# A routed two-layer network in one kernel: its last stage written out, with each group's preparation spread over two groups

## The chip, the cores and the metric

The kernel runs on one core of a Trainium2 chip. The metric is the device time of one execution in microseconds.

## What is computed

x is 128 x 32 rows of 256 numbers, T = 4096 tokens. Two layers follow each other, each a conditioning step and a mixture of experts. The last stage, which the change touches, is the second layer with a residual:

```
H   = x1 W^T + (x1 A_b^T) B_b^T * s_b          # per-batch LoRA adapter, chosen by itok
z   = H gate_w^T;  top 2 of 8;  shares = softmax of the top 2 over the tokens of a batch (axis 1)
for both slots:  up   = H w_up^T   + 2 * LoRA of the chosen expert (rank 16)
                 gate = H w_gate^T + 2 * LoRA of the chosen expert
                 c    = silu(gate) * up * share
mix = c0 + c1;  out = mix w_down^T + LoRA down of both slots + x1
```

x1 is the first layer's output plus its input; each token's row of it is the sum of two gathered expert rows, weighted by their shares. The hidden width is 704, cut into six chunks of 128 (the last has 64).

## The kernel before, in words

Three stages run one after the other. `phase_1` computes the first conditioning and the routing, `phase_2` the experts of the first layer over gathered rows, `phase_3` the second layer. float32 products are made of three float32r matmuls on a high and a low part (`mm3`, L106 to L108): low times high, high times low, high times high. So each activation is first split: ACT casts the high part, and DVE or POOL subtracts it for the low one.

`phase_3` works on NG = 8 groups of 512 tokens. Every engine has its own program, in an order written out by hand, and they meet at semaphores. A group g is *prepared*:

- POOL gathers the rows of y (`gather`, L1740), DVE adds them weighted to x (`combine`, L1586), SP loads x for it (`load`, L1219) and stores the sum (`store_x1`, L1223).
- PE turns the rows (`turn_x`, L1265); they are split (L1455, L1592); `adapters` multiplies by A, DVE masks (L1599) and splits the result (L1602), `project` makes H, split into yh and yl (L1464, L1606).
- `prepare_c` makes the logits, turns them (L1298), and makes the low-rank half of up; `prepare_ag` that of gate. ACT copies both (`take_ua`, L1474).
- DVE routes in 25 small steps (`route1_steps`, L230 to L253) with an exponential on ACT between them (`route_exp`, L1478). The exponential and the silu each make ACT load a table.
- PE turns the result (`turn`, L1311) and spreads it over the partitions in five matmuls (`spread`, L1322), each emptied by ACT (`take_spread`, L1488).
- DVE masks the low-rank halves (`mask_u`, L1630) in four products, each split (ACT L1494, POOL L1720, the last DVE L1633).

All of this uses the two PSUM banks `pf`, which also hold the output of `down`.

A group t is then *computed* in `body(t)`: for each chunk c PE runs `main(t, c)` (the dense part and slot 0) into one of two pairs of banks `pair`, then `delta(t, c)`, which adds slot 1's difference on top. After each of the two (the events (c, 0) and (c, 1)) ACT applies silu (L1501), DVE multiplies by the other half (L1638, the gate product) and by the share (L1640); after (c, 1) it adds both slots (L1644). ACT and POOL split the results (L1506, L1511, L1720). `accumulate(t, c)` and `down(t, ...)` multiply by the down weights; `down`'s last part, from L1389, adds the down LoRA, and DVE the residual (L1661). `main(t, c)` may overwrite its banks when the gate product of (c - 2, 1) is done: L1329.

In body t the whole preparation of group t + 1 is interleaved, and the gathers and combines of group t + 2. PE and ACT run body 0, a loop over pairs of bodies and body 7 (`over_pairs`); DVE and POOL end the loop earlier (`over_pairs_ahead`, L1195). In a loop, waits compare with a register, and `reach_then` counts that they were passed. A prologue prepares group 0 alone (L1439).

## Time and profile before

| what | us |
|---|---|
| median of 3 runs | 1373.42 |
| lowest, highest | 1370.11, 1383.82 |
| the profiled execution's span | 1373.0 |
| of it the last stage, from the first `turn_x` | 636.6 |

The profiled execution's span is its own time from the first to the last instruction, and lies 0.4 us under the median of the runs. In a line of the profile the names before the arrow are written, those behind it read, without buffer numbers. The idle time of an engine stands with what ended it.

### The profile page before, as it was taken

What the parts mean: (1) busy time and instruction counts of PE and PEld (TensorE: products, weight loads), DVE (VectorE), ACT (ScalarE), POOL (GpSimd) and SP (SyncE); (2) the same over time, 40 slices, a digit from 0 to 9 for tenths busy, and PEclk for the clock granted to TensorE, in tenths of its full rate; (3) what the DMA queues carried; (4) which work ended last, traced back from release to release, by engine and by line L of the source; (5) the groups of instructions that cost most, each with busy time, mean ns of one, the idle gap of its engine ahead of it and who ended that gap; (6) DMA issues with size and microseconds to landing.
All of it is one profiled execution on the core that took longest, in us unless ns stands there. A gap on an engine that the chain in (4) does not pass through costs nothing. (4 is left out here: it accounts for less than half of the span.)

```text
span 1373.0 us, 19807 instructions
## 1 busy us (share of the span) xinstructions
PE 1221.2 (89%) x5842; PEld 968.6 (71%) x5843; DVE 789.2 (57%) x1565; ACT 468.5 (34%) x887; POOL 538.3 (39%) x526
## 2 busy tenths in 40 slices
PE   6999999999999938999993699989798988989897
PEld 5787877878787726878872467767576766767676
DVE  4345345353543655555552577686767677785854
ACT  3332322323223213333330343443434343443522
POOL 0222223232222307556523254554535354552534
PEclk9999999999999958999995799989999999999999
DMA  5000000100000014444433101102010201101000
GB/s 191 24 20 28 24 24 23 43 28 23 23 28 24 5 28 118 128 117 120 118 78 98 62 24 39 54 8 77 16 62 23 69 23 38 54 8 46 0 31 16
DMA packets 52148, 67.44 MB, mean 49 GB/s; under 512 B 5819, under 2 KB 44497, under 8 KB 52049
## 3 DMA queue, kind: packets, MB, share of 16 engines
q1 hardware_dynamic: 45569, 49.00, 11.2%
q0 software_dynamic: 6528, 17.83, 4.7%
q8 instruction: 23, 0.38, 0.1%
q14 instruction: 28, 0.23, 0.1%
HBM read 44.79 MB, written 22.02 MB: 49 GB/s over the span
## 5 line engine op out<-in xcount | busy, mean ns | idle before, releaser
L1720 POOL TENSOR_TENSOR p_cl<-p_s,p_ch 128x512 fp32r<-128x512 f32 x96 | 142.1, 1496 | 247.6 <-ACT p_ch L1506 247.3
L826 POOL TENSOR_TENSOR p_hl<-p_s,p_hh 128x512 fp32r<-128x512 f32 x64 | 84.0, 1313 | 350.9 <-ACT p_hh L584 350.9
L675 DVE TENSOR_TENSOR p_s<-p_s,p_pair 128x512 f32<-128x512 f32 x64 | 43.9, 687 | 151.3 <-ACT p_s L579 150.2
L579 ACT ACTIVATE p_s<-p_pair 128x512 f32<-128x512 f32 x64 | 38.3, 598 | 233.7 <-PE p_pair L108 233.7
L1638 DVE TENSOR_TENSOR p_s<-p_s,p_pair 128x512 f32<-128x512 f32 x96 | 65.8, 685 | 79.8 <-ACT p_s L1501 78.2
L1501 ACT ACTIVATE p_s<-p_pair 128x512 f32<-128x512 f32 x96 | 56.5, 597 | 160.3 <-PE p_pair L108 160.2
L106 PE MATMUL p_pair<-w_xl,w_wh 128*128 128x512 f32 x256 | 102.2, 399 | 0.0
L107 PE MATMUL p_pair<-w_xh,w_wl 128*128 128x512 f32 x256 | 101.3, 396 | 0.0
L108 PE MATMUL p_pair<-w_xh,w_wh 128*128 128x512 f32 x256 | 101.1, 395 | 0.0
L106 PE MATMUL p_pair<-p_yl,w_wh 128*128 128x512 f32 x176 | 74.8, 425 | 26.7 <-DVE p_s L1638 26.2
L1740 POOL DMA_INDIRECT w_xraw<-y,p_places x64 | 67.7, 1058 | 57.9 <-DVE p_xc L1586 39.8
L106 PE MATMUL p_pair<-p_ul,w_wh 128*128 128x512 f32 x192 | 80.3, 418 | 5.1 <-DVE p_ul L1633 5.1
L1506 ACT CAST p_ch<-p_s 128x512 fp32r<-128x512 f32 x96 | 59.5, 620 | 71.7 <-DVE p_s L1640 49.2
L1093 POOL DMA_INDIRECT p_xg<-h,p_tokens x72 | 70.9, 985 | 27.5 <-POOL p_tokens L1089 13.8
L1640 DVE TENSOR_TENSOR p_s<-p_s,p_wv 128x512 f32<-128x512 f32 x96 | 77.6, 808 | 3.3
L107 PE MATMUL p_pair<-p_uh,w_wl 128*128 128x512 f32 x192 | 77.6, 404 | 0.0
L108 PE MATMUL p_pair<-p_uh,w_wh 128*128 128x512 f32 x192 | 77.2, 402 | 0.0
L108 PE MATMUL p_pair<-p_yh,w_wh 128*128 128x512 f32 x176 | 71.2, 405 | 0.0
L107 PE MATMUL p_pair<-p_yh,w_wl 128*128 128x512 f32 x176 | 71.2, 404 | 0.0
L1630 DVE TENSOR_TENSOR p_um<-p_ua,p_mk 128x512 f32<-128x512 f32 x32 | 56.1, 1771 | 19.3 <-POOL p_ul L1720 18.4
L1720 POOL TENSOR_TENSOR p_ml<-p_mx,p_mh 128x512 fp32r<-128x512 f32 (+1 forms) x48 | 61.5, 1281 | 13.9 <-ACT p_mh L1511 13.9
L106 PEld LDWEIGHTS p_pair<-p_yl,w_wh 128*128 128x128 f32 x176 | 34.4, 195 | 43.8 <-DVE p_s L1638 37.3
(317 smaller groups left out, 3407.3 us busy)
## 6 DMA issues: line engine op xcount, KB each, us to landing
y<-p_yb SPq DMA_DIRECT2D x72, 128.0 KB, 1.8
p_stage<-w SPq DMA_DIRECT2D x36, 121.5 KB, 2.5
w_xraw<-xT SPq DMA_DIRECT2D x8, 512.0 KB, 3.7
h<-p_rows SPq DMA_DIRECT2D x8, 512.0 KB, 3.2
p_xc<-x SPq DMA_DIRECT2D x8, 512.0 KB, 4.4
x<-p_xc SPq DMA_DIRECT2D x8, 512.0 KB, 3.0
p_yo<-x SPq DMA_DIRECT2D x8, 512.0 KB, 3.9
out<-p_yo SPq DMA_DIRECT2D x8, 512.0 KB, 3.0
```

The costliest lines, as they stand in the source:

```text
L106: pe.matmul(out, wh, xl, start=start, stop=False, skip_group_check=True)
L107: pe.matmul(out, wl, xh, start=False, stop=False, skip_group_check=True)
L108: return pe.matmul(out, wh, xh, start=False, stop=stop, skip_group_check=True)
L826: nc.gpsimd.tensor_tensor(hl[:, c % RING, :], s[:, c % 2, :], hh[:, c % RING, :], ALU.subtract).then_inc(h_lo, 1)
L1093: nc.gpsimd.indirect_dma_start(xg[:, j, :], None, A["h"], bass.IndirectOffsetOnAxis(ap=tokens[half][:, place:place + 1], axis=0)).then_inc ...
L1501: nc.scalar.activation(s[r(c), c % 2, i, :], up_gate(c)[0], ACT.Silu).then_inc(s_done, 1)
L1506: nc.scalar.copy(ch[r(c), c % 2, i, :], s[r(c), c % 2, i, :]).then_inc(c_hi, 1)
L1630: V.tensor_tensor(um[:, n % 2, :], ua[:, n // 2, :], mk[:, q, n % 2, :], ALU.mult).then_inc(um_done, 1)
L1638: V.tensor_tensor(sv, sv, up_gate(c)[1], ALU.mult).then_inc(m_done, 1)
L1640: V.tensor_tensor(sv, sv, wv[r(c), q, i, :], ALU.mult).then_inc(c_done, 1)
L1720: nc.gpsimd.tensor_tensor(out, a, b, ALU.subtract).then_inc(sem, 1)
L1740: nc.gpsimd.indirect_dma_start(yg[:, b % 2, k, :], None, A["y"], bass.IndirectOffsetOnAxis(ap=places[:, 2 * b + k:2 * b + k + 1], axis=0)) ...
```

## The change

The loops of `phase_3` are gone: every body is written out, waits compare with constants, and the counters of passed waits are dropped. Group t + 2 is now turned, projected and given its logits in body t, while the low-rank halves, routing, spreads and masks of group t + 1 stay there; gathers and combines are for group t + 3. So yh and yl have three buffers, and the prologue prepares groups 0 and 1 (group 1 in `pair` banks, `front(1)`) and combines group 2. `prepare_c` becomes `take_logits`, `down_up` and `turn_logits`, `prepare_ag` becomes `down_gate`, `route_part` becomes `take_logits`, `route_top`, `route_masks` and `route_shares`. Three spreads use the bank `pair[1][1]`. `mask_u` takes its four products in the order 0, 2, 1, 3. `ta` lies in `s` and no longer in `um`. The scratch for the descriptors of indirect DMAs is set to 8192 bytes. Steps keep their names and work where not said otherwise.

```diff
+YR = 3
+SPREADS = (0, 1, 3, 4, 2)
+MASKED = (0, 2, 1, 3)
...
-        yh, yl = m.sb("yh", [P, 2, KD, G], F32R), m.sb("yl", [P, 2, KD, G], F32R)
+        yh, yl = m.sb("yh", [P, YR, KD, G], F32R), m.sb("yl", [P, YR, KD, G], F32R)
...
-        ta = um
+        ta = s[:, (C1 - 1) % 2, :, :]
...
-        logits = pf[:, 1, 0:SUB * 2 * E].rearrange("p (s e) -> p s e", e=2 * E)
-        turned = pf[:, 0, :].bitcast(BF16)[0:NC1, 0:G]
+        pg = [pf[:, j, :] for j in range(2)]
+        turned = pf[:, 1, :].bitcast(BF16)[0:NC1, 0:G]
+        spread_bank = (pg[0], pg[1], pair[1][1][:, :], pair[1][1][:, :], pair[1][1][:, :])
...
+        def front(g):
+            return (pair[0][0][:, :], pair[0][1][:, :]) if g == 1 else (pg[0], pg[1])
+        def logits(g):
+            return front(g)[0][:, 0:SUB * 2 * E].rearrange("p (s e) -> p s e", e=2 * E)
...
+                for g in range(3):
                     if g:
                         load(g)
                     store_x1(g)
+                sp.wait_ge(mask_made, 1)
+                for t in range(NG):
+                    if t:
+                        store(t - 1)
+                        sp.wait_ge(stored, 16 * t)
+                    sp.wait_ge(x1_stored, 16 * (t + 1))
+                    sp.dma_start(yo[:, :, :], x1_v[:, of_group(t), :]).then_inc(res_in, 16)
+                    if t + 3 < NG:
+                        load(t + 3)
+                        store_x1(t + 3)
...
+                def down_up(g):
+                    if 0 < g < NG - 1:
+                        pe.wait_ge(x_lo, g + 2)
...
+                def down_gate(g):
+                    pe.wait_ge(ua_copied, 2 * g + 1)
+                    if 0 < g < NG - 1:
+                        pe.wait_ge(y_lo, g + 2)
...
                 def spread(g, n):
-                    pe.wait_ge(turned_copied, g + 1)
                     if n == 0:
-                        pe.wait_ge(ua_copied, 2 * g + 2)
-                    elif n > 1:
-                        pe.wait_ge(bc_copied, g * N_SEL1 + max(i for i in range(n) if BC[i][1] == BC[n][1]) + 1)
-                    i, bank = BC[n]
-                    pe.matmul(pf[:, bank, :], sel[:, i * P:(i + 1) * P], cT[:, :],
+                        pe.wait_ge(turned_copied, g + 1)
+                        if g < NG - 1:
+                            pe.wait_ge(route, (g + 1) * ROUTE1 + 2)
+                    if n == 2 and g > 0:
+                        pe.wait_ge(m_done, event(g - 1, C1 - 3, 1))
+                    if n > 2:
+                        pe.wait_ge(bc_copied, g * N_SEL1 + n)
+                    i = SPREADS[n]
+                    pe.matmul(spread_bank[n], sel[:, i * P:(i + 1) * P], cT[:, :],
                               start=True, stop=True).then_inc(bc_done, 1)
...
+                    main(t, 0)
+                    if g2:
+                        turn_x(t + 2)
+                    main(t, 1)
                     delta(t, 0)
+                    if g2:
+                        adapters(t + 2)
+                    if g1:
+                        down_up(t + 1)
+                    main(t, 2)
                     delta(t, 1)
                     accumulate(t, 0)
+                    if g2:
+                        project(t + 2)
+                    main(t, 3)
                     delta(t, 2)
                     accumulate(t, 1)
+                    if g2:
+                        take_logits(t + 2)
+                    if g1:
+                        down_gate(t + 1)
+                    main(t, 4)
+                    if g2:
+                        turn_logits(t + 2)
                     delta(t, 3)
+                    if g1:
+                        turn(t + 1)
                     accumulate(t, 2)
+                    main(t, 5)
+                    if g1:
+                        for n in range(3):
+                            spread(t + 1, n)
                     delta(t, 4)
                     accumulate(t, 3)
+                    if g1:
+                        spread(t + 1, 3)
                     delta(t, 5)
+                    if g1:
+                        spread(t + 1, 4)
+                    down(t, 0, 0, 4)
                     accumulate(t, 4)
+                    down(t, 1, 0, 2)
+                    accumulate(t, 5)
+                    down(t, 1, 2, 4)
+                    for c in (4, 5):
+                        for o in range(KD):
+                            down(t, o, c, c + 1)
+                    finish(t)
...
                 turn_x(0)
                 adapters(0)
                 project(0)
+                take_logits(0)
+                down_up(0)
+                turn_x(1)
+                turn_logits(0)
+                down_gate(0)
+                adapters(1)
+                project(1)
                 turn(0)
+                take_logits(1)
+                turn_logits(1)
...
+                    split_c(t, 1, 1)
+                    split_mix(t, 1)
+                    if g1:
+                        route_exp(t + 1)
+                    if g2:
+                        split_y(t + 2)
+                    silu(t, 3, 0)
+                    silu(t, 2, 1)
+                    split_c(t, 3, 0)
+                    split_c(t, 2, 1)
+                    if g2:
+                        take_logits(t + 2)
+                    split_mix(t, 2)
+                    if g1:
+                        take_ua(t + 1, 1)
+                    silu(t, 4, 0)
+                    silu(t, 3, 1)
+                    split_c(t, 4, 0)
+                    if g1:
+                        take_turned(t + 1)
+                    split_c(t, 3, 1)
+                    split_mix(t, 3)
+                    silu(t, 5, 0)
+                    if g1:
+                        take_spread(t + 1, 0)
+                        take_spread(t + 1, 1)
+                    split_c(t, 5, 0)
+                    silu(t, 4, 1)
+                    if g1:
+                        take_spread(t + 1, 2)
+                        split_u(t + 1, 0)
+                    split_c(t, 4, 1)
+                    if g1:
+                        split_u(t + 1, 1)
+                        take_spread(t + 1, 3)
+                    silu(t, 5, 1)
+                    split_mix(t, 4)
+                    if g1:
+                        take_spread(t + 1, 4)
+                    split_c(t, 5, 1)
+                    split_mix(t, 5)
+                    if g1:
+                        split_u(t + 1, 2)
+                        split_u(t + 1, 3)
...
+                def mask_u(g, n):
+                    i = MASKED[n]
+                    dve.wait_ge(ua_copied, 2 * g + i // 2 + 1)
+                    if n == 0:
+                        dve.wait_ge(logits_done, min(g + 2, NG))
+                    dve.wait_ge(bc_copied, g * N_SEL1 + i % 2 + 1)
+                    reach(dve, u_lo, 4 * g + n - 1)
+                    V.tensor_tensor(um[:, n % 2, :], ua[:, i // 2, :], mk[:, g % 2, i % 2, :], ALU.mult).then_inc(um_done, 1)
...
+                    if t:
                         add(t - 1)
+                    hidden(t, 0, 0)
+                    if g2:
+                        split_x(t + 2)
+                    if g1:
+                        route_top(t + 1)
+                    hidden(t, 1, 0)
+                    hidden(t, 0, 1)
+                    if g2:
+                        mask_adapters(t + 2)
+                    if g3:
+                        combine(t + 3, 0)
+                    if g2:
+                        split_adapters(t + 2)
+                    hidden(t, 2, 0)
+                    hidden(t, 1, 1)
+                    if g1:
+                        route_masks(t + 1)
+                    if g2:
+                        split_y(t + 2)
+                    if g3:
+                        combine(t + 3, 1)
+                    hidden(t, 3, 0)
+                    hidden(t, 2, 1)
+                    if g1:
+                        route_shares(t + 1)
+                    if g3:
+                        combine(t + 3, 2)
+                    hidden(t, 4, 0)
+                    gate(t, 3, 1)
+                    if g2:
+                        take_logits(t + 2)
+                    weigh(t, 3, 1)
+                    mix(t, 3)
+                    hidden(t, 5, 0)
+                    if g1:
+                        mask_u(t + 1, 0)
+                        mask_u(t + 1, 1)
+                    hidden(t, 4, 1)
+                    if g3:
+                        combine(t + 3, 3)
+                    hidden(t, 5, 1)
+                    if g1:
+                        mask_u(t + 1, 2)
+                        mask_u(t + 1, 3)
+                    tail(t)
+                    if g1:
+                        split_u(t + 1, 3)
...
+                    g1, g3 = t + 1 < NG, t + 3 < NG
+                    if g3:
+                        gather(t + 3, 0)
+                    split_c(t, 0, 0)
+                    if g3:
+                        gather(t + 3, 1)
+                    split_c(t, 1, 0)
+                    split_c(t, 0, 1)
+                    split_mix(t, 0)
+                    split_c(t, 2, 0)
+                    split_c(t, 1, 1)
+                    split_mix(t, 1)
+                    if g3:
+                        gather(t + 3, 2)
+                    split_c(t, 3, 0)
+                    split_c(t, 2, 1)
+                    split_mix(t, 2)
+                    if g3:
+                        gather(t + 3, 3)
+                    split_c(t, 4, 0)
+                    split_c(t, 3, 1)
+                    split_mix(t, 3)
+                    split_c(t, 5, 0)
+                    if g1:
+                        split_u(t + 1, 0)
+                    split_c(t, 4, 1)
+                    if g1:
+                        split_u(t + 1, 1)
+                    split_mix(t, 4)
+                    split_c(t, 5, 1)
+                    split_mix(t, 5)
+                    if g1:
+                        split_u(t + 1, 2)
...
-    nc = bacc.Bacc("TRN2", target_bir_lowering=False, num_devices=1)
+    nc = bacc.Bacc("TRN2", target_bir_lowering=False, num_devices=1, dynamic_dma_scratch_size=8192)
```

PE between the end of delta(t, 2) and main(t, 4), before (`p_pa` is accumulate's bank):

```order
L108 MATMUL p_pair<-p_uh,w_wh 128x512
L106 MATMUL p_pa<-p_cl,w_wh 128x512
L107 MATMUL p_pa<-p_ch,w_wl 128x512
L108 MATMUL p_pa<-p_ch,w_wh 128x512
L106 MATMUL p_pa<-p_cl,w_wh 128x512
L107 MATMUL p_pa<-p_ch,w_wl 128x512
L108 MATMUL p_pa<-p_ch,w_wh 128x512
L1329 REGISTER_ALU
L106 MATMUL p_pair<-p_yl,w_wh 128x512
```

PE at the same place after, from the end of accumulate(t, 1), in body 1:

```order
L108 MATMUL p_pa<-p_ch,w_wh 128x512
L1283 MATMUL p_pf<-p_yh,p_gw 16x512
L1285 MATMUL p_pf<-p_yl,p_gw 8x512
L1283 MATMUL p_pf<-p_yh,p_gw 16x512
L1285 MATMUL p_pf<-p_yl,p_gw 8x512
L106 MATMUL p_pf<-p_yl,w_wh 128x512
L107 MATMUL p_pf<-p_yh,w_wl 128x512
L108 MATMUL p_pf<-p_yh,w_wh 128x512
L106 MATMUL p_pf<-p_yl,w_wh 128x512
L107 MATMUL p_pf<-p_yh,w_wl 128x512
L108 MATMUL p_pf<-p_yh,w_wh 128x512
L106 MATMUL p_pair<-p_yl,w_wh 128x512
```

Behind accumulate(t, 1) now stand take_logits of group t + 2 (`p_gw`) and down_gate of group t + 1; `p_pair<-p_yl` is the start of main(t, 4).

ACT around the exponential, before (`p_vr` is the exponential, `p_ua` take_ua, `p_s<-p_pair` a silu):

```order
L1511 CAST p_mh<-p_mx 128x512
L1472 ISA
L93 REGISTER_ALU
L1474 COPY p_ua<-p_pf 128x512
L1477 ISA
L1478 ACT_TABLE_LOAD
L1478 ACTIVATE p_vr<-p_vr 128x128
L1497 REGISTER_ALU
L1501 ACT_TABLE_LOAD
L1501 ACTIVATE p_s<-p_pair 128x512
L1497 REGISTER_ALU
L1501 ACTIVATE p_s<-p_pair 128x512
```

ACT at the same place after, from the silus of (2, 0) and (1, 1):

```order
L1524 ACTIVATE p_s<-p_pair 128x512 x2
L1529 CAST p_ch<-p_s 128x512 x2
L1534 CAST p_mh<-p_mx 128x512
L1500 ACT_TABLE_LOAD
L1500 ACTIVATE p_vr<-p_vr 128x128
L1486 CAST p_yh<-p_pf 128x1024
L1524 ACT_TABLE_LOAD
L1524 ACTIVATE p_s<-p_pair 128x512 x2
L1529 CAST p_ch<-p_s 128x512 x2
L1491 COPY p_um<-p_pf 16x512
L1534 CAST p_mh<-p_mx 128x512
```

The exponential stood between the silus of (3, 0) and (2, 1) and take_ua; now split_y of group t + 2 (`p_yh`) stands behind it, and both silus behind that. The number of table loads is the same.

PE at the fourth and fifth spread (`p_cT,p_sel`), before:

```order
L1320 REGISTER_ALU
L1322 MATMUL p_pf<-p_cT,p_sel 128x512
L1350 REGISTER_ALU
L106 MATMUL p_pa<-p_cl,w_wh 128x512
L107 MATMUL p_pa<-p_ch,w_wl 128x512
L108 MATMUL p_pa<-p_ch,w_wh 128x512
L106 MATMUL p_pa<-p_cl,w_wh 128x512
L107 MATMUL p_pa<-p_ch,w_wl 128x512
L108 MATMUL p_pa<-p_ch,w_wh 128x512
L1320 REGISTER_ALU
L1322 MATMUL p_pf<-p_cT,p_sel 128x512
L1367 REGISTER_ALU
```

PE at the fourth and fifth spread after, from the end of accumulate(t, 3):

```order
L108 MATMUL p_pa<-p_ch,w_wh 128x512
L1329 MATMUL p_pair<-p_cT,p_sel 128x512
L106 MATMUL p_pair<-p_ul,w_wh 128x512
L107 MATMUL p_pair<-p_uh,w_wl 128x512
L108 MATMUL p_pair<-p_uh,w_wh 128x512
L106 MATMUL p_pair<-p_ul,w_wh 128x512
L107 MATMUL p_pair<-p_uh,w_wl 128x512
L108 MATMUL p_pair<-p_uh,w_wh 128x512
L1329 MATMUL p_pair<-p_cT,p_sel 128x512
L106 MATMUL p_pf<-w_wl,p_mh 128x256
```

Before, the whole of accumulate(t, 4) stood between the two and the first part of down ahead of them; now delta(t, 5) stands between them, both are written to `p_pair`, and down follows.

## Rows read from the trace of the kernel before

**Rows 1.** The page: busy time of each engine; the granted clock in 40 slices.
```profile
PE 1221.2 (89%) x5842; PEld 968.6 (71%) x5843; DVE 789.2 (57%) x1565; ACT 468.5 (34%) x887; POOL 538.3 (39%) x526
...
PEclk9999999999999958999995799989999999999999
```

**Rows 2.** Windows of the stage: length, busy us and count of each engine, clock, DMA share, GB/s.
```profile
736.40:781.80 45.40, 26.06 (x80) 16.92 (x81) 17.97 (x47) 13.01 (x19) 11.33 (x11) 0.69 0.21 69
781.80:1241.00 459.20, 414.40 (x1915) 320.89 (x1914) 332.49 (x486) 184.85 (x300) 229.05 (x180) 0.95 0.13 41
1241.00:1315.00 74.00, 66.52 (x318) 51.94 (x317) 51.09 (x73) 30.72 (x50) 29.65 (x21) 0.98 0.04 14
1315.00:1373.00 58.00, 48.61 (x244) 39.61 (x242) 28.95 (x35) 18.75 (x31) 25.52 (x18) 0.98 0.06 19
```

**Rows 3.** PE in order of time, body 4: start, us, engine, line, operation, tiles; idle before.
```profile
1126.19 0.40 PE L107 MATMUL p_pa<-p_ch,w_wl 128*128 128x512 f32 x1
1126.42 0.39 PE L108 MATMUL p_pa<-p_ch,w_wh 128*128 128x512 f32 x1
...
1131.69 0.80 PE L106 MATMUL p_pair<-p_yl,w_wh 128*128 128x512 f32 x1 [2.83 <-DVE p_s L1638]
1132.29 0.63 PE L107 MATMUL p_pair<-p_yh,w_wl 128*128 128x512 f32 x1
1132.71 0.63 PE L108 MATMUL p_pair<-p_yh,w_wh 128*128 128x512 f32 x1
...
1148.32 0.39 PE L1322 MATMUL p_pf<-p_cT,p_sel 22*128 22x512 bf16 x1 [1.45 <-ACT p_wv L1488]
```

**Rows 4.** Who waited for whom on PE, bodies 0 to 5: us, times, longest us.
```profile
PE p_pair L106 <- DVE p_s L1638: 21.2, 12, 2.8
PE p_pf L1322 <- ACT p_wv L1488: 8.5, 6, 1.8
PE p_pf L1311 <- DVE p_c L253: 7.1, 6, 2.5
```

**Rows 5.** ACT and DVE in order of time, body 4.
```profile
1123.56 1.28 ACT L1478 ACT_TABLE_LOAD   x1
...
1125.18 1.28 ACT L1501 ACT_TABLE_LOAD   x1
...
1133.98 1.25 DVE L250 CAST p_c<-p_vt 128x8 bf16<-128x8 f32 x1
```

**Rows 6.** Instructions by tile, bodies 0 to 5: ns min/median/max, first and last start.
```profile
L1638 DVE TENSOR_TENSOR p_s<-p_s,p_pair x72: 672/687/691, 782.7 to 1221.2; 128x512 f32<-128x512 f32 x60, 64x512 f32<-64x512 f32 x12
...
L1644 DVE TENSOR_TENSOR p_mx<-p_s x36: 682/1129/1836, 792.1 to 1223.1; 128x512 f32<-128x512 f32 x30, 64x512 f32<-64x512 f32 x6
...
L1630 DVE TENSOR_TENSOR p_um<-p_ua,p_mk x24: 676/1222/5121, 833.4 to 1226.8; 128x512 f32<-128x512 f32 x24
```

**Rows 7.** The page, groups: shapes, count | busy, mean ns | idle before.
```profile
L1093 POOL DMA_INDIRECT p_xg<-h,p_tokens x72 | 70.9, 985 | 27.5 <-POOL p_tokens L1089 13.8
...
L1630 DVE TENSOR_TENSOR p_um<-p_ua,p_mk 128x512 f32<-128x512 f32 x32 | 56.1, 1771 | 19.3 <-POOL p_ul L1720 18.4
```

**Rows 8.** SP and PE in order of time, prologue.
```profile
739.38 0.38 SPq L1219 DMA_DIRECT2D p_xc<-x  x1
...
779.07 0.79 PE L106 MATMUL p_pair<-p_ul,w_wh 128*128 128x512 f32 x1 [5.08 <-DVE p_ul L1633]
```

**Rows 9.** DMA issues: KB each, median us to landing.
```profile
p_xc<-x SPq DMA_DIRECT2D x8, 512.0 KB, 4.4
...
w_xraw<-y,p_places POOLq DMA_INDIRECT x64, 2.8
```

**Rows 10.** DVE and POOL in order of time, body 4.
```profile
1142.25 4.88 DVE L1630 TENSOR_TENSOR p_um<-p_ua,p_mk 128x512 f32<-128x512 f32 x2
...
1142.19 2.54 POOL L1720 TENSOR_TENSOR p_cl<-p_s,p_ch 64x512 fp32r<-64x512 f32 x2
1144.69 1.28 POOL L1720 TENSOR_TENSOR p_ml<-p_mx,p_mh 128x512 fp32r<-128x512 f32 x1
```

480 lines of the change are left out of this document (200 added, 280 removed).

## The prediction

> **What bounds the kernel now.** I read the page first, then the stage by windows cut where PE turns the next group's rows (L1265), then who waits for whom on PE, then PE, ACT, DVE and POOL in order of time in one group, and last the durations of the tiles. The page says that PE is busy for 89% of the span, and that its granted clock dips again and again in the second half [rows 1]. The change lies in the last stage, so only that part counts: from the first row turned at 736.4 us to the end, 636.6 us.
>
> The windows [rows 2] give four parts: a prologue of 45.4 us; six bodies (t = 0 to 5) in 459.2 us, 76.5 each; body 6 with the start of body 7 in 74.0; the rest of body 7 in 58.0. In the six bodies PE is busy for 414.4 us, so it stands idle for 44.8, or 7.5 a body. At a mean clock of 0.95 about 46 us of the six bodies lie at 1.2 GHz (0.05 x 2 x 459.2). There one 512-column matmul follows another after 0.43 us (1132.29 to 1132.71) and not after 0.23 (1126.19 to 1126.42) [rows 3]; nearly half of those 46 us is lost, less what is idle anyway: some 20 us, 3.3 a body. That leaves 76.5 - 7.5 - 3.3 = 65.7 us of matmuls at 2.4 GHz, which no reordering removes. DVE is busy for 55 us of 76.5, POOL for 38.
>
> The idle time has three main causes in these bodies [rows 4]: 21.2 us for the gate product (DVE L1638) that frees the `pair` banks for the next `main`; 8.5 for a spread bank that ACT must empty; 7.1 for the routing numbers that `turn` transposes. The longest, 2.83 us, stands before `main(t,4)` [rows 3], and behind it the clock is low. Its cause is in the order: between delta(t,2) and main(t,4) PE has only the six matmuls of accumulate(t,1), 1.4 us, while the same result must go through ACT and DVE. There ACT loads two tables of 1.28 us around the exponential before it takes the two silus [rows 5], and DVE is inside the routing.
>
> **The change part by part.**
> Nothing is computed less: PE's 65.7 us a body stay, only their places move.
>
> *Cover for the pair banks.* Work for group t+2 and t+1 now stands between delta and main: before main(t,2) adapters and down_up (12 x 0.23 = 2.8 us; before 1.4), before main(t,4) accumulate, take_logits and down_gate (16 x 0.23 = 3.7; before 1.4). The chain behind a delta is silu 0.6, gate 0.69, some 0.2 of signals, so 1.5, plus at most one DVE instruction in the way. I walked through one body with these durations from the start of main(t,0): gate(0,1) ends at 12.2 and main(t,2) can start at 13.3; gate(1,1) at 20.5 against 24.3; gate(2,1) at 31.2 against 33.4; gate(3,1) at 40.7 against 41.1. The first three waits go. The last has 0.4 us of room, since route_shares (8 small steps, 2 to 4.6 us as they lie now, the worst 1.25 alone [rows 5]; I take 4) and one combine (1.0) stand before hidden(4,0); I leave 0.5 a body for it, 0 to 1.5. The exponential with its tables falls while PE runs project(t+2), when ACT has 2 us of room.
>
> *Routing.* route_shares(t+1) ends at 37.2 in this walk and turn(t+1) comes up at 39.7: its wait of 1.0 to 2.5 goes.
>
> *The spreads.* Here a wait stays and grows. The fourth spread stands before delta(t,5), the fifth right behind it, on one bank (`pair[1][1]`). Before, the fourth was emptied under accumulate(t,4) and cost 1.45 us at 1148.32 [rows 3]. Now the fifth waits for ACT's take_spread(3), which stands behind split_c(4,1) and split_u(1), which want from DVE two masked products and hidden(4,1). From the end of main(t,5), PE is through delta(t,5) at 5.5 us. DVE: hidden(5,0) to 2.2, two products (L1630), gate and weigh (1.4); ACT: two casts and the copy (1.9). With products of 0.7 the copy ends at 6.9, a wait of 1.4; with 1.77 each, their mean [rows 7], at 9.1, a wait of 3.6; with the 4.88 us that a pair once took, 4.9. The median is 1.22 [rows 6], so I take 2.6. Queued behind it on PE are down, accumulate(4) and (5) and finish; all of them wait less long than that, as their splits end earlier (accumulate(5) is wanted 3 us after its POOL split).
>
> *Clock.* One stretch of about 3.4 us at 1.2 GHz a body behind that wait: 1.7 us, 0 to 3.3 (now 3.3).
>
> A body is then 65.7 + 2.6 + 0.5 + 1.7 = 70.5 us, between 67.1 and 75.4 by these ends; I use 69 to 74.5, as they don't fall together. Six bodies: 6 x (70.5 - 76.5) = -36.
>
> *Prologue.* It now also turns, adapts and projects group 1 and takes its logits: 36 matmuls, 8 us at 2.4 GHz, and DVE does eight combines more before its last masks. load(1) is issued at 739.38 [rows 8] and lands 4.4 us later [rows 9], in time for combine(1,0) behind the first mask. combine(1,2) and (1,3) each need a gather that waits for the slot (2.5 us of issue, 2.8 to land [rows 9]), which hides behind project(0). The chain then is: combine(1,3) at 756.4, split_x(1) 762.6, split_adapters(1) 766.6, split_y(1) 773.6, combine(2,3) 780.8, and the four masked products with their splits, 7 us as now (to 779.07). So the split masked products are ready at 788 where it is now at 779.1, the wait of 5.1 us [rows 8] stays about as it is, and at the prologue's low clock of 0.69 I add 2: +11, between +6 and +16. The 8 us moved here are not saved in the bodies, which prepare one group ahead more, but in body 6.
>
> *Body 6* has no second group ahead: 74.0 - 7.8 (turn_x 1.0, 28 matmuls 6.4, turn_logits 0.4) and idle of 5.5 where it is 7.5, as the cover is thinner: -9.5, -7 to -11. *Body 7* prepares nothing before or after: 0.
>
> *Loops written out.* Waits on constants take the place of registers and passed counters on ACT, DVE, POOL and SP. The register steps take 0.03 to 0.06 us and stand beside PE's work; body 0, already written out, took 74.5 against 78.3 for the next, but part of that is clock. I count 0, 0 to -1 a body. POOL's gathers and SP's loads for group t+3 have two groups' time to land where now they have one; the sequence on SP (store, its landing, residual load, load, store) ends near 11 us of a body, and combine(t+3,0) asks at 15. It costs nothing while that holds.
>
> Sum: -36 + 11 - 9.5 = -34.5 on the profiled execution's 1373.0 us, 1338.5. The median of the three runs is 1373.42, so 1339.
>
> **A rule that speaks against it.** Gate products, one operand in PSUM, take 672 to 691 ns whatever POOL does; DVE instructions with both operands in SBUF spread from 0.68 up to 5.12 us [rows 6]. In [rows 10] two masked products stand still while POOL runs three splits back to back, from 1142.19 to 1145.97. The Trainium skill (SBUF — State Buffer, "Who interferes with whom") says of this that VectorE and GpSimd share one port pair as an exclusive lock, and that a VectorE instruction with two SBUF inputs contends with a GpSimd one that reads SBUF. By that rule the trace agrees, and denser groups raise the odds of a meeting.
>
> **The rivals.**
> *A, the lock eats half of it.* POOL's 38 us and DVE's two-operand instructions (12 weigh, 6 mix, 4 mask, 2 splits, 2 of the tail, 0.69 each uncontended [rows 6], and 8 combines of half the size, 21 us) need 59 us of one resource: 77% of a body of 76.5, 84% of one of 70.5. If ten of them wait 0.4 us longer, and gate(3,1), with 0.4 us of room, lies behind them, a body is 74.5: 6 x 4 more, 1363. For it: the medians of 1.13 (mix) and 1.22 (mask) over 0.69. Against it: DVE is idle for 21 us a body and the walk leaves most chains 1 to 4 us of room.
> *B, slower.* The same lock at its worst, at gate(3,1) and the spread: if the 26 two-operand instructions meet POOL as badly as the masks do now (1.77 - 0.69 = 1.1 us each, 28 us, now some 11), DVE comes to 72 us busy and, with its own waits, a body to 80. 6 x 3.5 + 11 - 5 = +27, 1400. It decides from about 8 us of added contention a body, beyond which DVE, not PE, sets the period. Against it: POOL stands idle for half of a body.
> *C, the change doesn't do what it says*: the third y buffer is paid for by halving the scratch of the gathers' descriptors. If it ran full, gathers of the second stage would wait for landings too; 72 gathers [rows 7] of 1 us more, half hidden, add 36: 1375. No row shows such a wait now.
> *D, the prologue is dearer*, 20 instead of 11: 1348, inside the range.
>
> **How the numbers follow.** Forecast, bodies of 69 to 73 and D: 0.74, 1325 to 1353. A: 0.18, 1354 to 1368, of which 0.08 falls below 1359.7. B: 0.05. C: 0.03, of which 0.02 within 1%. A measurement of this kernel tells about 1% (14 us) from no change: faster 0.74 + 0.08 = 0.82, same 0.10 + 0.02 = 0.12, slower 0.06. The range leaves out B and C, the upper end of A and the lowest corner: 1325 to 1363.
>
> **What would show it.** Right: the waits of L106 `pair` for L1638's successor fall below 5 us in six bodies; `turn` waits for nothing; rows of ACT's copy from the spread bank release PE six times, 1.4 to 4 us each; turn_x rows stand 69 to 73 us apart; the clock in the six bodies is at 0.97 or more; main(0,0)'s second half starts near 788. Wrong: turn_x rows 75 us apart or more (A or B; then mean durations of mix, weigh and mask are up); gather rows of the second stage longer than 1.0 us (C); a first body that starts after 795 (D).

## The result, and the profile after

| | us |
|---|---|
| kernel before, median in this comparison | 1373.68 |
| changed kernel, median of 4 runs (lowest, highest) | 1318.11 (1316.12, 1323.81) |
| ratio after to before, 95% interval | 0.9589 [0.9563, 0.9614] |
| predicted time and range | 1339.0, 1325 to 1363 |
| profiled span, before and after | 1373.0, 1314.6 |

Faster, as forecast, but by 55.6 us and not by 34.5. The page, the lines of [rows 1]:

```profile
PE 1199.8 (91%) x5842; PEld 963.4 (73%) x5843; DVE 754.2 (57%) x1567; ACT 466.4 (35%) x889; POOL 544.4 (41%) x526
...
PEclk9999999999999985999999579999999998989899
```

The stage in windows cut as in [rows 2] (prologue, six bodies, body 6, rest of body 7; the last two cuts lie 4 us behind an `add` of DVE in both):

```profile
736.40:790.50 54.10, 35.84 (x119) 23.71 (x120) 24.94 (x63) 15.96 (x25) 20.90 (x23) 0.72 0.31 97
790.50:1198.40 407.90, 391.51 (x1916) 313.99 (x1915) 299.61 (x478) 183.52 (x300) 223.62 (x169) 0.97 0.13 41
1198.40:1259.70 61.30, 59.13 (x281) 47.39 (x280) 44.29 (x67) 27.41 (x46) 30.81 (x21) 0.94 0.05 18
1259.70:1314.60 54.90, 47.86 (x241) 39.02 (x239) 26.83 (x35) 18.64 (x31) 26.17 (x18) 0.99 0.06 20
```

The stage still begins at 736.40. The prologue is 54.1 us instead of 45.4, the six bodies 407.9 instead of 459.2 (68.0 each instead of 76.5), body 6 61.3 instead of 74.0, and what is left of body 7 54.9 instead of 58.0. The differences are +8.7, -51.3, -12.7 and -3.1: -58.4, which is the difference of the spans. PE's instructions are the same 5842.

Who waited for whom on PE from 790 to 1260 (us, times, longest), against [rows 4]:

```profile
PE p_pair L1329 <- ACT p_wv L1510: 14.4, 12, 1.7
PE p_pa L106 <- POOL p_cl L1834: 4.0, 4, 1.4
```

The 21.2 us for the gate product and the 7.1 us for the routing have gone. The spread's wait stays, as forecast, and a new one stands at `accumulate(t,5)`. In time order in body 1 (rows of [rows 3] and [rows 8]; the first is the start of `main(0,0)`'s second half):

```profile
789.05 0.50 PE L106 MATMUL p_pair<-p_ul,w_wh 128*128 128x512 f32 x1 [1.71 <-DVE p_ul L1700]
...
895.29 0.39 PE L106 MATMUL p_pair<-p_yl,w_wh 128*128 128x512 f32 x1
...
903.59 0.38 PE L1329 MATMUL p_pair<-p_cT,p_sel 22*128 22x512 bf16 x1 [1.73 <-ACT p_wv L1510]
...
906.23 0.38 PE L1329 MATMUL p_pair<-p_cT,p_sel 22*128 22x512 bf16 x1 [0.66 <-ACT p_wv L1510]
...
913.87 0.49 PE L106 MATMUL p_pa<-p_cl,w_wh 64*128 64x512 f32 x1 [1.38 <-POOL p_cl L1834]
```

The spread waits in two parts, 1.73 us before the fourth and up to 0.66 before the fifth. DVE's products (as [rows 6], 790 to 1200):

```profile
L1705 DVE TENSOR_TENSOR p_s<-p_s,p_pair x73: 678/687/692, 791.4 to 1199.1; 128x512 f32<-128x512 f32 x61, 64x512 f32<-64x512 f32 x12
...
L1716 DVE TENSOR_TENSOR p_mx<-p_s x36: 682/693/1671, 799.2 to 1180.8; 128x512 f32<-128x512 f32 x30, 64x512 f32<-64x512 f32 x6
...
L1695 DVE TENSOR_TENSOR p_um<-p_ua,p_mk x24: 673/676/3018, 833.2 to 1184.0; 128x512 f32<-128x512 f32 x24
```

The medians of mix and mask fell from 1129 and 1222 ns to 693 and 676, the uncontended value.

**A body in an account that closes.** From one `add` of DVE (L1661, after L1739) to the next, bodies 1 to 5, PE's steps from one matmul's start to the next sum up as follows, per body. "Ideal" is every matmul at the median start-to-start time of its shape at 2.4 GHz; "across waits" is what the step from the last matmul before a wait to the first after it takes beyond the ideal and the idle row; a step that starts at 1.2 GHz has all its excess in the last line.

| us per body | before | after |
|---|---|---|
| ideal | 61.63 | 61.65 |
| idle rows over 0.05 us | 7.66 | 2.52 |
| across waits (7.2 and 2.2 of them) | 1.10 | 0.35 |
| small pauses without an idle row | 2.65 | 1.71 |
| extra at 1.2 GHz | 3.85 | 1.81 |
| sum; measured | 76.89; 76.88 | 68.04; 68.03 |

So of the 8.8 us that a body got shorter, 5.1 are idle rows, 1.7 are pauses that the idle rows leave out, and 2.0 are time at 1.2 GHz. The matmuls themselves are the same.

### The profile page after: what moved, and what is told of

Its sections match the earlier page's. It is cut to its first block and busy times, and to the rows that moved or that the text cites. A ratio compares the mean times of both kernels' runs of the same rounds, so it can differ in the third digit from the quotient of the medians.

```text
span 1314.6 us, 18971 instructions
## 1 busy us (share of the span) xinstructions
PE 1199.8 (91%) x5842; PEld 963.4 (73%) x5843; DVE 754.2 (57%) x1567; ACT 466.4 (35%) x889; POOL 544.4 (41%) x526
## 5 line engine op out<-in xcount | busy, mean ns | idle before, releaser
L1834 POOL TENSOR_TENSOR p_cl<-p_s,p_ch 128x512 fp32r<-128x512 f32 x96 | 150.2, 1578 | 220.6 <-ACT p_ch L1529 220.6
L106 PE MATMUL p_pair<-w_xl,w_wh 128*128 128x512 f32 x262 | 105.4, 402 | 4.5 <-DVE w_xl L1644 2.3
L108 PE MATMUL p_pair<-w_xh,w_wh 128*128 128x512 f32 x262 | 104.4, 398 | 0.0
L107 PE MATMUL p_pair<-w_xh,w_wl 128*128 128x512 f32 x262 | 104.3, 398 | 0.0
L1857 POOL DMA_INDIRECT w_xraw<-y,p_places x64 | 61.7, 964 | 38.7 <-DVE p_xc L1637 22.2
L1711 DVE TENSOR_TENSOR p_s<-p_s,p_wv 128x512 f32<-128x512 f32 x96 | 74.1, 772 | 3.3
L106 PE MATMUL p_pair<-p_yl,w_wh 128*128 128x512 f32 x176 | 71.0, 404 | 1.7 <-DVE p_s L1705 1.4
L1834 POOL TENSOR_TENSOR p_ml<-p_mx,p_mh 128x512 fp32r<-128x512 f32 (+1 forms) x48 | 66.0, 1375 | 0.0
L106 PEld LDWEIGHTS p_pair<-w_xl,w_wh 128*128 128x128 f32 x262 | 49.9, 190 | 16.4 <-DVE p_xal L1659 2.9
L106 PE MATMUL p_pf<-w_wl,p_mh 128*128 128x256 f32 (+1 forms) x192 | 60.3, 314 | 0.0
```

What stands on the lines that cost most here:

```text
L106: pe.matmul(out, wh, xl, start=start, stop=False, skip_group_check=True)
L107: pe.matmul(out, wl, xh, start=False, stop=False, skip_group_check=True)
L108: return pe.matmul(out, wh, xh, start=False, stop=stop, skip_group_check=True)
L1711: V.tensor_tensor(sv, sv, wv[r(c), t % 2, i, :], ALU.mult).then_inc(c_done, 1)
L1834: nc.gpsimd.tensor_tensor(out, a, b, ALU.subtract).then_inc(sem, 1)
L1857: nc.gpsimd.indirect_dma_start(yg[:, b % 2, k, :], None, A["y"], bass.IndirectOffsetOnAxis(ap=places[:, 2 * b + k:2 * b + k + 1], axis=0)) ...
```

## The experiments

Twelve runs in four batches, each with its own runs of the kernel before (medians 1373.5 to 1375.2). All eight edited versions of the changed kernel lie within 1% of it, seven of them within 0.4%, so for those seven the verdict comes from the rows.

**1. Writing out alone.** The kernel before, with its loops over groups written out and nothing moved:

```diff
-                over_pairs(act, body)
+                written_out(body)
```

> The kernel before with its last stage written out and nothing else: every body stands there, waits compare with constants, the order is the old one. My theory (the gain comes from the new order, the loops cost nothing beside PE's work): 1368 to 1375, PE's waits as before. Rival (the loops' register steps and counted waits delay ACT and DVE between a delta and the next main, so writing out is worth much by itself): 1350 to 1362, and PE's wait for the gate product before main(t,4) falls from 2.8 us to under 2.

Measured: 1368.43 (1367.05 to 1371.30), ratio 0.9946 [0.9929, 0.9964]. A body falls from 76.9 to 75.2 us; of these 1.6 us only 0.5 is idle time of PE, and 1.3 is time at 1.2 GHz (2.6 us instead of 3.8). The register instructions are what goes: inside the loop DVE's small routing steps start 0.15 us after the last one's end, written out 0.03 us. The trace shows one reason why that brings little. In body 2 a cast of 128x8 elements takes 2.48 us, where it took 1.42 before (1.3 to 2.5 over the six bodies, now 2.5 in all of them), and PE's wait of 2.83 us is still 1.93. That is under the 2 us which I gave to the rival, though the time is not:

```profile
970.05 2.48 DVE L243 CAST p_if<-p_i 128x8 f32<-128x8 uint32 x1
```

```profile
976.29 0.50 PE L106 MATMUL p_pair<-p_yl,w_wh 128*128 128x512 f32 x1 [1.93 <-DVE p_s L1645]
```

The cast ends at 972.53, and POOL's two splits, back to back, at 972.49:

```profile
969.96 1.30 POOL L1727 TENSOR_TENSOR p_cl<-p_s,p_ch 128x512 fp32r<-128x512 f32 x1
971.21 1.28 POOL L1727 TENSOR_TENSOR p_ml<-p_mx,p_mh 128x512 fp32r<-128x512 f32 x1
```

**2. The gathers' places.** The kernel before, POOL's gathers and the second combine nearer to where the changed kernel has them:

```diff
+                        if ahead and n == 7:
+                            combine(t + 2, 1)
...
-                            if ahead:
-                                combine(t + 2, 1)
...
-                GATHER = (3, 5, 6, 9)
+                GATHER = (0, 1, 5, 8)
```

> The kernel before with POOL's four gathers of a body at events 0, 1, 5 and 8 instead of 3, 5, 6 and 9, and the second combine at event 7. Theory of the lock (the masked products were slow because POOL, held back by its gathers, ran splits back to back beside them): the masked products fall from a mean of 1.8 us to under 1.1, the wait for the spread bank falls, 1360 to 1367. Rival (the gathers' place doesn't matter, DVE and POOL meet anyway): masked products above 1.5 us, 1371 to 1377.

Measured: 1373.14, ratio 0.9993 [0.9978, 1.0008]; the mean masked product 1.71 us instead of 1.89. Both moves together are worth nothing measurable. They are not without effect, though: PE's wait for the gate product grows from 22.2 to 29.6 us (790 to 1260), up to 4.4 at a time, since the second combine (1.1 us) now stands directly ahead of gate(3,1), and the waits for the routing and the spreads shrink from 15.6 to 11.6. What the gathers' places do by themselves, this run doesn't separate.

**3. No cover at `main(t,4)`.** The changed kernel with `take_logits` and `down_gate` ahead of `delta(t,2)`: six matmuls, not 16, stand between it and `main(t,4)`.

```diff
-                    delta(t, 2)
-                    accumulate(t, 1)
                     if g2:
                         take_logits(t + 2)
                     if g1:
                         down_gate(t + 1)
+                    delta(t, 2)
+                    accumulate(t, 1)
                     main(t, 4)
```

> The changed kernel with take_logits and down_gate ahead of delta(t,2) instead of behind accumulate(t,1), so that main(t,4) has the old cover of six matmuls. If a wait costs its idle time, the low clock behind it and a refill of the pipeline: main(t,4) waits 1 to 2.5 us in the bodies, clock lower, 1332 to 1345. If it costs only its idle time: 1325 to 1331. If the cover was not what removed the wait: 1316 to 1321.

Measured: 1323.07 (1318.56 to 1326.46), between two of the ranges that I gave, so the rows decide. Body 1, the starts of `main(t,4)` and `main(t,5)`:

```profile
891.80 0.50 PE L106 MATMUL p_pair<-p_yl,w_wh 128*128 128x512 f32 x1
...
900.35 0.50 PE L106 MATMUL p_pair<-p_yl,w_wh 128*128 128x512 f32 x1 [0.28 <-DVE p_s L1705]
```

At `main(t,4)` no idle row is over 0.05 us. The gate product costs 0.3 us five times, and at `main(t,5)`. My prediction had credited this cover with the end of the longest wait. It has no part in it.

**4. The fourth copy earlier.** The changed kernel with ACT's `take_spread(t+1, 3)` ahead of `split_c(t,4,1)`:

```diff
                         split_u(t + 1, 0)
+                    if g1:
+                        take_spread(t + 1, 3)
                     split_c(t, 4, 1)
                     if g1:
                         split_u(t + 1, 1)
-                        take_spread(t + 1, 3)
```

> The changed kernel with ACT's copy of the fourth spread ahead of split_c(t,4,1) and split_u(1). If the wait of 1.7 us before the fifth spread is what is left of a body: it goes in six or seven bodies with its low clock, 1298 to 1308. If the chain over silu(5,1), DVE, ACT and POOL to accumulate(t,5) sets the end of a body: the wait moves there, to 2 to 3 us, and the time stays at 1314 to 1320.

Measured: 1312.97 (1310.88 to 1317.01), ratio 0.9556 [0.9531, 0.9581], between the two ranges; the rows are those of the second theory. Bodies 1 to 4 stay at 67.6 to 67.7 us:

```profile
903.01 0.38 PE L1329 MATMUL p_pair<-p_cT,p_sel 22*128 22x512 bf16 x1 [1.73 <-ACT p_wv L1510]
...
904.92 0.39 PE L1329 MATMUL p_pair<-p_cT,p_sel 22*128 22x512 bf16 x1
...
913.30 0.49 PE L106 MATMUL p_pa<-p_cl,w_wh 64*128 64x512 f32 x1 [2.11 <-POOL p_cl L1835]
```

The fifth spread's wait of 0.66 is gone and `accumulate(t,5)`'s has grown from 1.38 to 2.11. So the end of such a body is set by the chain silu, gate, weigh, ACT's cast and POOL's split of chunk 5, and a wait taken off PE ahead of it comes back behind it.

**5. The changed kernel again**, for the next three:

> The changed kernel once more, as the measure for the other three of this batch. 1316 to 1324 us, bodies 1 to 5 at 67.6 to 68.8 us, PE idle 3.3 us a body.

Measured: 1320.57 (1318.96 to 1321.97), ratio 0.9598 [0.9574, 0.9622]; bodies of 68.2, idle 2.2.

**6. The chain shortened in three places.** ACT's third and fourth copies earlier (the fourth as in experiment 4), and DVE's last combine at the end of its body:

```diff
                     split_c(t, 5, 0)
-                    silu(t, 4, 1)
                     if g1:
                         take_spread(t + 1, 2)
+                    silu(t, 4, 1)
...
                     hidden(t, 4, 1)
-                    if g3:
-                        combine(t + 3, 3)
                     hidden(t, 5, 1)
...
                         split_u(t + 1, 3)
+                    if g3:
+                        combine(t + 3, 3)
```

> The changed kernel with the chain at a body's end shortened in three places: ACT copies the third spread ahead of silu(4,1) and the fourth ahead of split_c(4,1), and DVE's combine(t+3,3), which stood for 2.95 us ahead of gate(5,1), goes to the end of DVE's body. Theory (a body's end is set by the chain silu, gate, weigh, ACT cast, POOL split before accumulate(5)): the waits of 1.73, 0.66 and 1.4 us all shrink, bodies fall from 67.6 to 65 to 66.3 us, 1301 to 1311. Rival (PE's own work sets it, or the combine's cost only moves to the tail of the next body): bodies stay at 67.3 or more, 1312 to 1320.

Measured: 1315.02 (1312.41 to 1318.57), ratio 0.9554 [0.9523, 0.9584], bodies of 67.6. A miss: I expected 1301 to 1311, and the rival's time came. Both waits are still there (seven of up to 1.2 us at the spread, seven of up to 1.4 at `accumulate(t,5)`), and the mean masked product rose from 0.92 to 1.53 us. Experiments 4 and 6 are the fastest medians, but their intervals overlap with the changed kernel's, so I don't claim that they beat it.

**7 and 8. The exponential on ACT.** The changed kernel with the exponential and its two table loads behind `silu(t,3,0)`; then that and the edit of experiment 3 together:

```diff
-                    if g1:
-                        route_exp(t + 1)
                     if g2:
                         split_y(t + 2)
                     silu(t, 3, 0)
+                    if g1:
+                        route_exp(t + 1)
                     silu(t, 2, 1)
```

> The changed kernel, but ACT takes the exponential with its two table loads again between silu(3,0) and silu(2,1), where the kernel before has it; the 16 matmuls between delta(t,2) and main(t,4) stay. In the changed kernel gate(2,1) ends at 885.23 and main(t,4) starts near 888.7; the exponential moves the gate by 2.1 us (0.6 of silu(2,1)'s own place, table load 1.28, exponential 0.31, table load 1.28, less the time ACT is idle there), still ahead of main(t,4). Either theory, the cover on PE or the order on ACT and DVE, so expects no wait above 0.5 us at main(t,4). But route_shares then stands later on DVE, ahead of gate(3,1), which has about 1.1 us of room before main(t,5): a wait of 0 to 1.5 there. 1318 to 1328; below 1320 if cover and order are each enough alone.

> As the kernel a_exp, and also the ten matmuls of take_logits and down_gate ahead of delta(t,2), so that only the six of accumulate(t,1) stand between delta(t,2) and main(t,4), as before the change. Theory of the order on ACT: the wait at main(t,4) comes back, 1.8 to 2.8 us in six bodies with a stretch at 1.2 GHz behind it (the kernel with the exponential early and no cover had 0.3), so 2 to 4 us a body, 1332 to 1345. Rival (the 2.83 us of before came from something else that the change took out, as the routing on DVE): wait below 0.8, time within 5 us of the changed kernel without cover, 1318 to 1328.

Measured: 1322.35 and 1322.73, so 2 us over experiment 5, with bodies of 68.6 in both. The expectation is wrong in one point of fact, and so are the section on the change and the prediction: the kernel before has the exponential one step later, behind `silu(t,2,1)` and `take_ua` and ahead of `silu(t,4,0)` and `silu(t,3,1)`. The edit still puts 2.9 us of ACT between two silus. In both, bodies 0 to 4 wait 0.3 to 0.4 us at `main(t,5)`, and the longest wait for a gate product up to body 6 is 0.86 us, once, at `main(6,4)`; in bodies 0 to 5 `main(t,4)` doesn't wait even without cover. That is not the 1.8 to 2.8 that the theory "ACT's order made it" asked for. That theory falls too, and sent me back to the trace of before.

**What the trace of before says.** PE in order of time, body 2, has the 2.83 us here:

```profile
976.29 0.50 PE L106 MATMUL p_pair<-p_yl,w_wh 128*128 128x512 f32 x1 [2.83 <-DVE p_s L1638]
```

This `main` comes behind `accumulate(t,2)` and six matmuls of `prepare_ag` (971.94 to 973.08), and has two blocks of `p_yl` and two of `p_ul`, where `main(t,4)` at 964.39 has four and four. It is `main(t,5)`, whose last chunk is half as wide. It needs gate(3,1). `main(t,4)` itself never waits more than 0.10 us in the kernel before. DVE's rows lead up to it:

```profile
965.18 1.81 DVE L1644 TENSOR_TENSOR p_mx<-p_s 128x512 f32<-128x512 f32 x1
966.92 0.16 DVE L235 COPY p_vt<-p_v 128x8 f32<-128x8 f32 x1
...
970.26 1.42 DVE L243 CAST p_if<-p_i 128x8 f32<-128x8 uint32 x1
...
973.70 0.31 DVE L249 STREAM_TRANSPOSE p_vt<-p_vr 128x128 f32<-128x128 f32 x1
974.23 0.69 DVE L1638 TENSOR_TENSOR p_s<-p_s,p_pair 128x512 f32<-128x512 f32 x1 [0.22 <-DVE p_vt L249]
974.95 0.69 DVE L1640 TENSOR_TENSOR p_s<-p_s,p_wv 128x512 f32<-128x512 f32 x1
975.56 0.68 DVE L1638 TENSOR_TENSOR p_s<-p_s,p_pair 128x512 f32<-128x512 f32 x1
```

ACT has the two silus done at 971.67 and 972.16:

```profile
969.78 1.28 ACT L1501 ACT_TABLE_LOAD   x1
971.07 1.09 ACT L1501 ACTIVATE p_s<-p_pair 128x512 f32<-128x512 f32 x2
```

DVE takes the first only at 974.23, behind 7.1 us of routing steps (966.92 to 974.01). The last four experiments test that.

**9. The routing block cut.** The kernel before, with the masks and sums of the routing behind hidden(3,1) on DVE:

```diff
                         route1_steps(V, steps, 2 + SUB, EXP1)
+                    elif part == 2:
                         reach_then(dve, turned_done, g, dve_passed)
...
-                    else:
                         route1_steps(V, steps, CUT1, ROUTE1)
```

> The kernel before, with the routing's middle block cut on DVE: steps up to the exponential stay behind hidden(2,1), the masks and sums go behind hidden(3,1) with the rest. Theory: gate(3,1) ends some 5 us earlier, the wait of 2.83 at main(t,5) goes to below 0.5 in six bodies, but the routing ends as much later, so turn(t+1) waits 3.5 to 5 us instead of 1.0 to 2.5, and the time stays within 8 us of the kernel before, 1367 to 1381: with logits one group ahead the routing has no place that costs nothing. Rival (the wait at main(t,5) is ACT's or PE's): it stays above 2, and turn's wait grows all the same, 1385 or more.

Measured: 1390.36 (1388.62 to 1395.24), ratio 1.013 [1.010, 1.016].

```profile
978.76 0.51 PE L106 MATMUL p_pair<-p_yl,w_wh 128*128 128x512 f32 x1 [0.30 <-DVE p_s L1638]
...
987.26 0.49 PE L1311 MATMUL p_pf<-w_ident,p_c 128*22 128x128 bf16 x3 [5.45 <-DVE p_c L253]
```

With only DVE's order changed, the wait at `main(t,5)` goes from 2.83 to 0.30 us: DVE's routing block was its cause. It comes back at `turn(t+1)`, six waits of 30.1 us together where there were 7.1. The time is in the rival's range and 9 us over mine, but the rival had the wait at `main(t,5)` stay above 2. I had the mechanism and put its price too low. So with logits one group ahead, neither of the two places tried for the routing was good.

**10. The block put back.** The changed kernel with `route_masks` directly ahead of `route_shares`, in front of gate(3,1):

```diff
                     hidden(t, 1, 1)
-                    if g1:
-                        route_masks(t + 1)
...
                     hidden(t, 2, 1)
                     if g1:
+                        route_masks(t + 1)
                         route_shares(t + 1)
```

> The changed kernel, but DVE takes route_masks(t+1) only behind hidden(t,2,1), right ahead of route_shares(t+1), so that the routing again stands in one block ahead of hidden(t,4,0) and gate(t,3,1), as in the kernel before. Theory now: the 2.83 us of the kernel before stand at main(t,5), not at main(t,4) (in time order the main that waits has four column blocks of three matmuls, not six, and comes behind accumulate(t,2)), and they come from DVE, which stands in the routing block from 966 to 974.1 when silu(3,1) is ready, so gate(3,1) is late; PE's cover and ACT's tables do not matter. From hidden(2,1)'s end at 886.6: masks 2 to 3.9, shares 4.2, combine 1.0, hidden(4,0) 1.4, gate 0.7 end at 895.9 to 897.8, where main(t,5) starts at 895.3: waits of 0.6 to 2.5 at main(t,5) in the bodies and up to 1.2 at turn(t+1), 1325 to 1338. Rival (DVE's place does not matter): no wait there, 1316 to 1322.

Measured: 1319.81 (1316.88 to 1322.31), no wait at `main(t,5)`: the rival's result, since written out and without the top steps the block takes 5.7 us and just fits: gate(3,1) ends at 896.43 and `main(t,5)` starts at 896.49.

**11. The whole block put back.** `route_top` too, and the exponential where the kernel before has it:

```diff
-                    if g1:
-                        route_top(t + 1)
...
                     if g1:
+                        route_top(t + 1)
                         route_masks(t + 1)
                         route_shares(t + 1)
```

> As the kernel a_block, and also DVE's route_top in the same block and ACT's exponential behind take_ua(t+1,1), ahead of silu(t,4,0), which is where the kernel before has both. In a_block the block takes 5.7 us (887.73 to 893.48) and gate(3,1) ends at 896.43, just as main(t,5) starts (896.48): no room is left. route_top adds 1.2 us on DVE, and the tables may hold silu(4,0) up to another 1. Theory (the routing block on DVE ahead of gate(3,1) is what made the 2.83 us): a wait of 1.2 to 2.5 at main(t,5) in the bodies, 1326 to 1338. Rival (writing out alone took it away, the logits two ahead had no part): no wait above 0.5, 1316 to 1323.

Measured: 1323.38 (1317.02 to 1325.26), just over the rival's range and not clear of the changed kernel. Behind the block PE waits again, in bodies 0 to 4 (DVE, then PE, body 1):

```profile
891.74 0.17 DVE L243 CAST p_if<-p_i 128x8 f32<-128x8 uint32 x1
...
896.67 0.68 DVE L1704 TENSOR_TENSOR p_s<-p_s,p_pair 128x512 f32<-128x512 f32 x1
```

```profile
897.41 0.50 PE L106 MATMUL p_pair<-p_yl,w_wh 128*128 128x512 f32 x1 [0.57 <-DVE p_s L1704]
```

0.57 us, less than the 1.2 I asked for at least, but more than the rival's 0.5. From the copy (L235) to the transposition (L249) this block takes 4.8 us; before it took 7.1. The cast makes 1.25 us of that (0.17 against 1.42: it starts as POOL's splits end, at 891.77), the shorter gaps between the steps 1.7; two other steps (L235, L238) take 0.6 us more than before.

**12. No cover at `main(t,2)`.** The changed kernel with `adapters` and `down_up` ahead of `delta(t,0)` (and PE's wait for `added` ahead of `down_up`, since its bank is now written earlier):

```diff
-                    delta(t, 0)
                     if g2:
                         adapters(t + 2)
                     if g1:
+                        reach(pe, added, t)
                         down_up(t + 1)
+                    delta(t, 0)
                     main(t, 2)
```

> The changed kernel, but adapters(t+2) and down_up(t+1) stand ahead of delta(t,0), so that no matmul stands between delta(t,0) and main(t,2) (before the change 6, in the changed kernel 12). Theory of the cover, at this place alone: in the kernel before main(t,2) waits 1.0 us behind 6 matmuls of 1.4, so gate(0,1) is ready 2.4 us after delta(t,0); without cover a wait of 1.5 to 2.4 us at main(t,2) in seven bodies, with more of the span at 1.2 GHz, 1330 to 1341. Rival (as at main(t,4), the gate is early anyway once DVE is free): below 0.5, 1316 to 1323.

Measured: 1330.38 (1327.87 to 1331.24), ratio 0.9673 [0.9641, 0.9704], 12 us over the changed kernel and clear of it.

```profile
872.16 0.50 PE L106 MATMUL p_pair<-p_yl,w_wh 128*128 128x512 f32 x1 [1.41 <-DVE p_s L1706]
```

Seven waits of 1.41. Here the cover is real: without it PE waits 1.41 us, and 12 matmuls of 0.23 hide all of it.

## Why the prediction was right in direction and too small in size

The parts, in the profiled execution: prologue forecast +11, measured +8.7; six bodies -36, -51.3; body 6 -9.5, -12.7; body 7 0, -3.1.

*What held.* No wait for a gate product is left in the six bodies (before there were two a body, at `main(t,2)` and `main(t,5)`); `turn` waits for nothing; the spread wait stays on ACT's copy; `main(0,0)`'s second half at 789.05 for a forecast of 788. The walk put gate(3,1) 0.4 us ahead of its `main`: it ends at 894.90, and `main(t,5)` starts at 895.29. The loops at 0 to -1 a body came out at -1.6 (75.2 for 76.9), outside the range: I had counted the register steps' own 0.03 to 0.06 us, and not the gap of 0.15 us on DVE that comes with them.

*The step that failed most: "65.7 us of matmuls at 2.4 GHz, which no reordering removes".* That figure was the total less idle less clock (76.5 - 7.5 - 3.3), and so held what waits leave beside their idle rows. The account shows it: ideal, across waits and small pauses together are 65.4 before and 63.7 after, with the same ideal. A wait costs, beyond its idle row, 0.16 us in the step across it (1.10/7.2; 0.35/2.2) and, at a 512-column float32 product, 0.11 in the next (0.34 instead of 0.23), so up to 0.27; five waits a body less are some 1.35 of the 1.7. The rest lies in other small pauses and is not explained. So the remainder that I called fixed came out 2.0 us a body lower, 12.0 of the 15.3 by which I missed the six bodies. No run was made for this alone, but the same sum over the other traces goes with the number of waits: 65.5 with 7.2 waits (experiment 1), 64.3 with 4.6 (experiment 3), 64.2 with 4.0 (experiment 12), and an ideal of 61.6 or 61.7 in each.

*The spread wait* of 2.6 and the 0.5 at the gate: 3.1 forecast, 2.5 idle measured, with the new wait at `accumulate(t,5)` in it. I had the spread's wait before the fifth, behind the fourth copy; 1.73 us of it stands before the fourth, behind the third copy, a step that I had not walked through. I had written that everything queued behind the spread "wait less long than that". That fails at `accumulate(t,5)` in four bodies; by experiment 4 this place, not the spread, sets the end of most bodies. The masked products, median 0.68 us, met POOL far less than the 1.22 that I carried over. That median was a poor value to carry: it lies between two heaps, with half of the products at 0.7 us and half at 1.7 to 5.1, and no product took 1.2. Why the meetings went, no run isolates: in experiment 2, with gathers and a combine moved in the kernel before, all but one body keep one product of 4.1 to 4.3 us, and experiment 6 shows that a moved combine brings the meetings back. *Clock*: 1.7 forecast, 1.8 measured. A body is then 63.7 + 2.5 + 1.8 = 68.0 and not 65.7 + 3.1 + 1.7 = 70.5.

*The right outcome, by luck, for a wrong reason: the cover for the pair banks.* I put the 2.83 us at `main(t,4)`, with six matmuls of cover and ACT's tables as the cause. They stood at `main(t,5)`, with 12 matmuls of cover, and DVE's routing block as the cause (experiment 9). At that place the change even takes cover away: down_gate's six matmuls went elsewhere and only `turn` and accumulate stand there. As far as the runs show, what removes the wait is the spread of the routing, and beside it the written-out steps and a cast that no longer waits for POOL: the logits of group t+1 are ready a whole body ahead, so that the top steps and the masks run long before. Going back from the changed kernel: the block in one piece but without top steps, 0 (experiment 10); whole, 0.57 (experiment 11); with the old order but written out, 1.93 (experiment 1); with registers, 2.83. (In the kernel before itself, bodies 0 and 5, which DVE runs outside its loop, wait 1.93 and 1.96.) No single edit owns the 2.83 us. Cover does own the 1.0 us at `main(t,2)` (experiment 12), and had I read it right I would have forecast the same end of these waits.

*Prologue.* 8.7 for 11. The split masked products came 10.0 us later (789.05 for 779.07; I had 9). The 2 us that I added for the low clock came out as -1.3: the six matmuls behind them take 1.45 us at a granted clock of 1.0 (2.4 GHz), where they took 2.73 at 0.5 (1.2 GHz). I had kept the wait for the products whole, and it shrank from 5.08 to 1.71 us; that changes nothing by itself, since the products set the time. *Body 6* gave 3.2 more (its own terms, -7.8 and -2.0, make -9.8 and not the -9.5 that I wrote): I left 5.5 us of its idle time "as the cover is thinner", and its rows over 0.2 us sum to 7.3 before (six waits) and 2.0 after (two). Thin cover did not matter, for the reason just told. *Body 7* gave 3.1 though nothing is prepared in it: its idle rows over 0.2 us sum to 4.5 before (2.32, 0.91, 1.31) and 2.2 after (1.41, 0.49, 0.33). Writing out alone does not do it (58.1 us from `add` to `add`, where it was 57.4 before and is 54.3 after). For 0.9 us of it the rows show how: before, ACT cast the high part of (0, 0) behind silu(1,0), so POOL's split ran from 1321.09 to 1322.35, beside DVE's weigh of (1, 0), which took 1.64 us; now the cast stands ahead of that silu, the split ends at 1263.90, and the weigh starts at 1265.27 and takes 0.69. The next gate product is what `main(7,2)` waits for, 2.32 us before and 1.41 after. For the rest no run shows which edit it is.

*The rivals.* A and B, the lock, did not come: the medians above are at the uncontended value. The mechanism is there, though, and in experiment 1 it seems to have taken back part of the gain: the 2.48 us cast ends with POOL's splits. The Trainium skill (SBUF — State Buffer, "Who interferes with whom") says that a cast whose operands meet some conditions can enter a mode that uses the pair shared with GpSimd, and that the later of two fully blocks. The trace agrees for this cast of 128x8 elements, 2.48 and 1.42 us beside POOL's splits, 0.17 without. In one point it shows more: the cast, which started at 970.05, waited for the second split too, which started at 971.21. So instructions with one operand have to be counted too, which rival A did not. C did not come: gathers of the second stage take 986 ns where they took 985 [rows 7], and the last stage starts at 736.40 for 736.36 before.

## What to carry to other kernels

Before explaining a wait, fix which step it stands at by what surrounds it: count its blocks and name what came before; a helper's line and a tile's name fit several steps. Then ask when each producer had its inputs: here ACT's first result was ready 2.6 us before DVE took it, and what DVE did in between was the cause, whatever PE had for cover. And don't treat "total less idle" as fixed work: build it up from the matmuls' start-to-start times, since every wait costs more than its idle row, here 0.16 to 0.27 us. And look at the spread of a duration before carrying its median over.

## What the runs showed of the hardware

- A DVE cast of 128x8 elements takes 0.17 us alone, 1.42 and 2.48 us when it starts in one of POOL's splits from SBUF and a second follows at once, and then ends within 0.04 us of the second's end. It doesn't always wait: the cast of 1.42 us starts 0.14 us before the first split's end, and one in the changed kernel (876.68), which starts 0.15 us before the end of a split with another behind it, takes 0.18. No run shows what decides.
- Waits with register operands on DVE, each with a register step that counts it, put 0.15 us between small dependent steps (kernel before, in the loop); with constants it is 0.03 us (experiment 1).
- At 2.4 GHz the 512-column float32 matmul behind a wait is followed after 0.34 us and the later ones after 0.23. A matmul's row lasts 0.39 us where the next starts after 0.23, so an idle row, which begins at its end, leaves out 0.16 us of the pause.
- Bodies with waits of 1.73, 0.66 and 1.38 us and bodies with 1.73 and 0.6 and a stretch of 3.4 us at 1.2 GHz last the same 67.6 us in the changed kernel: the low clock there costs nothing, which fits experiment 4: the end of these bodies is set by a chain on the other engines.
